# Third layer of a graph network: eight gathered groups summed ahead of the dense products, x loaded and split in five pieces

## The chip, the cores and the metric

The kernel runs on one core of a Trainium2 chip. The metric is the device time of one execution in microseconds (us); the state of a measurement is the median of several executions. The engines of the core are called PE (TensorE, matmuls), PEld (its weight loads), DVE (VectorE), ACT (ScalarE), POOL (GpSimd) and SP (SyncE, which here only issues DMAs).

## The reference

Four layers of a graph neural network over 3125 nodes of 128 features and 100000 edges (sorted by destination), each with a residual sum and a layer norm. The change is in the last one, which the reference numbers 3 (counted from 0 in its names, L3):

```python
def _L3_gnn_ref(x, W_rel, W_self_w, W_self_b, edge_index, edge_type):
    n = x.shape[0]
    out = x @ W_self_w.T + W_self_b
    src = edge_index[0]
    dst = edge_index[1]
    h = jnp.einsum('nd,rdo->rno', x, W_rel)
    msg = h[edge_type, src]
    agg = jax.ops.segment_sum(msg, dst, num_segments=n)
    deg = jax.ops.segment_sum(jnp.ones_like(dst, dtype=x.dtype), dst, num_segments=n)
    deg = jnp.maximum(deg, 1.0)[:, None]
    out = jax.nn.relu(out + agg / deg)
    return out
...
x = _layernorm(x + _L3_gnn_ref(x, L3_gnn_W_rel, L3_gnn_W_self_w, L3_gnn_W_self_b, edge_index, edge_type_8), axis=-1)
```

The kernel sums first and multiplies afterwards: for every node and each of the eight edge types it adds up the rows of x of the edges that end there (the tile `by_type`, 128 features by 8 types by 3200 node columns), and a later stage multiplies these sums by `W_rel`. The stage that makes `by_type` is the one that the change touches.

## The kernel before

The stages run one after another, with a barrier of all engines between them. The function `typed_sum` is one stage, from about 2934 to 3612 us of the profiled execution; after it `combine_layer` multiplies by the weights and stores the output.

The 100000 edges are cut into 261 groups of 384 (three chunks of 128). The edges of one group end in a window of 16 nodes, so a group contributes a block of 128 features by 8 types by 16 nodes, 128 columns, to `by_type`. There are two ways to make such a block.

**Dense groups** (the first 92, in 23 quads of 4). A table of counts (`type_codes`, made earlier, two bits for each type and source node) says how often each of the 3200 nodes is the source of an edge of each type and target. For each quad, DVE takes the digit of one type out of the codes (`take`, L1785, eight per quad), ACT casts it to bf16 into `whole` (L1772, eight per quad, two slots in turn), and PE multiplies all of x by it: 25 node tiles times 3 bf16 parts of x, that is 75 matmuls of 512 columns (L1872) into the PSUM tile `product`. The three parts `x_part` come from `split` (L781 to L784: cast, subtract, cast, subtract), once, at the head of the stage. x is first loaded into `rows_x`, which is a view of the second slot of `whole`, so in the trace the load and the split are named `whole<-x`, `x_part<-whole` and `whole<-whole,x_part`.

**Gathered groups** (the other 169). POOL issues three indirect DMAs per group (L1756, 507 in all), each of which fetches 128 rows of x by their index into one of `RING = 6` buffers `rows`. DVE makes a one-hot tile `hot` from type and target (`make`, L1792, three instructions per group, `UN = 3` buffers). PE multiplies `rows` by `hot` in fp32 into a PSUM tile `sums` (`sum_rows`, L1861, three matmuls in the program, six passes in the trace). DVE adds the result to `by_type` at the window (`add_gathered`, L1801).

POOL may issue group k once PE has summed group k - 6; PE may sum group k once its `hot` is made, its rows have landed and DVE has added group k - 3.

What sets the order is written out by hand. On PE, the table `after` says behind which of the 575 node tiles (23 quads of 25) each gathered group is summed; it spreads the 169 groups evenly over all 575, so a quad has seven or eight of them, at a place that shifts from quad to quad. On DVE the order within quad q is a loop over s: take digit s of quad q + 1, add the s-th gathered group of quad q, make the one-hot of the group three later; at s = 2 the four blocks of quad q - 1 are added first. PE waits at the head of each quad for all eight casts of that quad (L1867 in the listing), and before the first one for the whole split of x. At the head of the stage the loop on DVE is:

```python
            make(0)
            for r in range(TYPES):
                take(0, r)
                if r < UN - 1:
                    make(r + 1)
            dve.wait_ge(x_loaded, 16)
            split(step, nc, lambda j: x_part[:, :, j, :], rows_x, rows_x).then_inc(x_split, 1)
```

The load of x is one DMA of 1.6 MB on SP's queue, between the loads of the codes of the first and of the second quad.

## Time and profile before

| | us |
|---|---|
| median of three executions | 3717.75 |
| the three executions | 3717.75, 3718.02, 3706.87 |
| the profiled execution, its own time | 3713.05 |
| its span, from first to last instruction | 3711.3 |
| the stage `typed_sum` in it | about 2934 to 3612 |

The profile is that of one execution. In a timeline, each row has the start of an instruction (or of several alike, merged) from the beginning of the span, its length, engine, source line, what it writes and reads, and in brackets how long its engine had been idle and what ended this. "issue" is idle time in which the engine waited for nothing that the profile shows. The time outside the span is 3713.05 - 3711.3 = 1.75 us.

### The profile page before, as it was taken

To read this page: it belongs to the slowest core of one execution; us is meant where nothing else is said; L and a number is where in the kernel's file an instruction comes from. 1 tells how busy PE (TensorE), PEld (TensorE's weight loads), DVE (VectorE), ACT (ScalarE), POOL (GpSimd) and SP (SyncE) were. 2 spreads that over 40 slices of the span, in tenths; PEclk is the share of its full clock that TensorE was granted. 3 is DMA by queue.
4 is the path that set the end of the run, shared out by engine and by line. 5 is a ranking of instruction groups with operands and counts; after the bars stand their busy time and mean duration, and the time that the engine had idled before them with its cause. 6 is when DMAs were issued, how large, how long until landed. Compare 5 with 4: busy or idle time off the path is not lost. (4 is left out here: it accounts for less than half of the span.)

```text
span 3711.3 us, 54273 instructions
## 1 busy us (share of the span) xinstructions
PE 2429.8 (65%) x14721; PEld 1488.4 (40%) x14804; DVE 2179.2 (59%) x7011; ACT 1477.5 (40%) x2008; POOL 1866.7 (50%) x1914
## 2 busy tenths in 40 slices
PE   3988789953664455455445004888886587888767
PEld 1444445531342242143123002666664354444436
DVE  7999754683870591294089327787875543443433
ACT  4965596350129508805920001222211244444421
POOL 2000000000377577677767753777776277777760
PEclk9999889986769759957965556998997599999998
DMA  0100000378451252153133112212121222222211
GB/s 32 72 19 2 12 7 0 80 176 113 117 164 23 67 164 50 24 158 90 13 99 93 24 18 58 53 52 53 53 53 47 62 64 68 66 65 64 69 45 42
DMA packets 221292, 234.86 MB, mean 63 GB/s; under 512 B 139537, under 2 KB 183066, under 8 KB 221018
## 3 DMA queue, kind: packets, MB, share of 16 engines
q1 hardware_dynamic: 161694, 154.77, 14.9%
q0 software_dynamic: 58944, 77.06, 9.5%
q8 instruction: 99, 1.62, 0.2%
q14 instruction: 171, 1.40, 0.1%
q10 hardware_dynamic: 384, 0.00, 0.0%
HBM read 191.85 MB, written 39.85 MB: 62 GB/s over the span
## 5 line engine op out<-in xcount | busy, mean ns | idle before, releaser
L1317 POOL DMA_INDIRECT rows<-ranked_rows,where x800 | 770.1, 963 | 250.6 <-issue 238.6
L1756 POOL DMA_INDIRECT rows<-x,source x507 | 511.3, 1008 | 227.3 <-issue 218.6
L1966 POOL DMA_INDIRECT rows<-x,spot x435 | 420.7, 967 | 177.1 <-issue 128.6
L1547 PE MATMUL keys<-diagonal,marks 128*128 128x128 bf16 x2500 | 320.1, 305 | 252.6 <-DVE found_in L1408 230.9
L1872 PE MATMUL product<-whole,x_part 128*128 128x512 bf16 x1671 | 411.2, 389 | 88.1 <-DVE x_part L784 44.6
L1772 ACT CAST whole<-weighted 128x1600 bf16<-128x1600 uint16 x184 | 276.5, 1524 | 368.0 <-DVE weighted L1785 367.8
L1119 POOL MEMSET a_diag<- 128x8 f32 x1 | 0.1, 105 | 771.0 <-POOLq L115 771.0
L1408 DVE MAX8 found_in<-keys 128x8 f32<-128x768 f32 (+1 forms) x400 | 378.3, 988 | 11.0 <-PE keys L1547 6.0
L1547 PEld LDWEIGHTS keys<-diagonal,marks 128*128 128x128 bf16 x2500 | 231.0, 135 | 342.0 <-DVE found_in L1408 261.1
L965 PE MATMUL acc<-hop_parts,adj 128*128 128x384 bf16 x1875 | 314.3, 332 | 25.7 <-DVE hop_parts L784 25.7
L1521 PE MATMUL rank<-below,minus_half 128*128 128x512 bf16 (+1 forms) x504 | 187.3, 372 | 213.4 <-ACT squares L1569 213.2
L1566 ACT ACTIVATE below<-score,their_scores 128x1664 bf16<-128x1664 f32 (+1 forms) x150 | 242.4, 1616 | 166.1 <-PE rank L1533 133.9
L1401 DVE SCALAR_TENSOR_TENSOR tied<-squares,later 128x128 bf16<-128x128 bf16 x75 | 22.0, 295 | 444.2 <-ACT squares L1569 444.1
L2011 DVE TENSOR_SCALAR hot_low<-keys_row,low,weight_part 128x128 bf16<-128x128 int16 x1044 | 277.9, 329 | 6.8 <-issue 6.8
L1872 PEld LDWEIGHTS product<-whole,x_part 128*128 128x128 bf16 x1725 | 171.3, 100 | 264.3 <-ACT whole L1772 48.4
L1801 DVE TENSOR_TENSOR by_type<-by_type,sums 128x128 f32 x169 | 48.7, 288 | 354.4 <-PE sums L1861 335.2
L505 DVE TENSOR_SCALAR hot_key<-keys_row,key 128x400 bf16<-128x400 int16 x783 | 246.8, 315 | 4.7 <-PE code_ps L572 1.9
L965 PEld LDWEIGHTS acc<-hop_parts,adj 128*128 x1875 | 185.9, 99 | 153.8 <-issue 35.7
L1569 ACT ACTIVATE squares<-below 128x1664 bf16<-128x1664 bf16 (+1 forms) x150 | 230.4, 1536 | 4.7
L2084 PE MATMUL count<-hot_key,hot_low 128*128 128x400 bf16 x1044 | 199.6, 337 | 17.4 <-DVE hot_low L2011 11.7
L559 PE MATMUL count<-hot_key,hot_low 128*128 128x400 bf16 x783 | 175.8, 333 | 47.7 <-DVE hot_low L507 20.8
L1603 ACT ACTIVATE ez<-e 128x40 f32<-128x40 f32 x20 | 4.7, 236 | 497.9 <-DVE e L1443 497.9
(297 smaller groups left out, 4644.1 us busy)
## 6 DMA issues: line engine op xcount, KB each, us to landing
marks<-edge_marks SPq DMA_DIRECT2D x100, 800.0 KB
edge_marks<-adj SPq DMA_DIRECT2D x25, 800.0 KB, 5.4
rows<-ranked_rows,where POOLq DMA_INDIRECT x800, 2.4
type_codes<-code SPq DMA_DIRECT2D x23, 400.0 KB, 2.4
weighted<-type_codes SPq DMA_DIRECT2D x23, 400.0 KB, 3.2
rows<-x,source POOLq DMA_INDIRECT x507, 2.6
rows<-x,spot POOLq DMA_INDIRECT x435, 2.5
score<-neighbour_scores SPq DMA_DIRECT2D x4, 832.0 KB, 4.6
```

Of the source, the lines that this page charges most:

```text
L505: nc.vector.tensor_scalar(hot_key[:, b, c, :], g.keys_row[:, 0:KEYS], key[:, n, c:c + 1], None, ALU.is_equal)
L965: ins = nc.tensor.matmul(acc[b][:, :], adj[:, k, ds((i * UN + b) * P, P)], h[hop % 2][:, k, :], start=(k == 0), stop=(k == TILES - 1))
L1317: pool.indirect_dma_start(rows[:, h % 2, t, k, :], None, att.ranked[h], bass.IndirectOffsetOnAxis(ap=where[:, h, t, k:k + 1], axis=0))\
L1408: nc.vector.max(found_in[:, n % 2, p * TOPK:(p + 1) * TOPK], keys[p % 2][:, 0:(b - a) * P])\
L1547: ins = nc.tensor.matmul(keys[p % 2][:, (c - a) * P:(c - a + 1) * P], marks[:, n % RING, c, :], diagonal[:, h % 2, c, :].bitcast(BF16), st ...
L1566: nc.scalar.activation(below[:, m % 2, 0:n], score[:, lo * P:hi * P], ACT.Sign, scale=-1.0, bias=att.theirs[:, t, h:h + 1]).then_inc(signe ...
L1569: nc.scalar.activation(squares[:, m % 2, 0:n], below[:, m % 2, 0:n], ACT.Square).then_inc(squared, 1)
L1756: pool.indirect_dma_start(rows[:, k % RING, c, :], None, x, bass.IndirectOffsetOnAxis(ap=cols["source"][:, n, c:c + 1], axis=0))\
L1772: nc.scalar.copy(whole[:, q % 2, :, :, r, :].rearrange("p t g w -> p (t g) w"), digit[r % 2].rearrange("p (a w) -> p a w", w=WIN)).then_in ...
L1872: ins = nc.tensor.matmul(product[q % 2][:, :], x_part[:, t, j, :], whole[:, q % 2, t, :, :, :].rearrange("p g r w -> p (g r w)"), start=(t ...
L1966: pool.indirect_dma_start(rows[:, j, c, :], None, x, bass.IndirectOffsetOnAxis(ap=spot[:, j, c:c + 1], axis=0))\
L2011: ins = nc.vector.tensor_scalar(hot_low[:, j % PLACES, c, part, :], g.keys_row[:, 0:P], cols["low"][:, ds(i * BATCH + j, 1), c], weight_pa ...
```

## The change

Three edits, all in `typed_sum`.

- The first eight gathered groups (`FIRST = 8`) leave the table `after`. PE sums them at the very head of the stage, before any product, and does not wait for the split of x first. The other 161 groups are spread over the 575 node tiles, which makes seven in every quad. DVE makes the first three one-hot tiles before anything else, and adds the eight groups, making eight more one-hot tiles, between the end of the split and the first quad's loop.
- x is loaded by five DMAs of five node tiles each (`load_pieces`, a function that other stages use), each with a semaphore of its own.
- The split is done in the same five pieces, each after one of the first five digits is taken; on PE the first quad waits for piece t // 5 only ahead of node tile t.

The number of dense groups, of gathers, of matmuls and of casts is the same. On DVE the split becomes 20 instructions in place of 4.

```diff
--- before.py
+++ after.py
@@ -1709,14 +1709,16 @@
 
     nc = g.nc
     RING, UN, SLOTS = 6, 3, 2
+
+    FIRST = 8
     width = TYPES * WIN
     gathers = list(range(DENSE_TYPED, GROUPS))
     N = len(gathers)
     STEPS = QUADS * TILES
 
     after = {}
-    for k in range(N):
-        after.setdefault(min(-(-(k + 1) * STEPS // N), STEPS) - 1, []).append(k)
+    for k in range(FIRST, N):
+        after.setdefault(min(-(-(k + 1 - FIRST) * STEPS // (N - FIRST)), STEPS) - 1, []).append(k)
     in_quad = [[k for st in range(q * TILES, (q + 1) * TILES) for k in after.get(st, [])] for q in range(QUADS)]
     with g.phase(gpsimd_transfers=True) as ctx:
         whole = g.sbuf(ctx, "whole", [P, SLOTS, TILES, QUAD, TYPES, WIN], BF16)
@@ -1730,7 +1732,8 @@
             "p (t d) -> p t d", d=D)
         product = [g.psum(ctx, "product", [P, 512], F32) for _ in range(2)]
         sums = [g.psum(ctx, "sums", [P, 512], F32) for _ in range(UN)]
-        x_loaded, x_split, vec = (g.sem(ctx, n) for n in ("x_loaded", "x_split", "vec"))
+        x_loaded = [g.sem(ctx, "x_loaded") for _ in range(TILES // PIECE)]
+        x_split, vec = g.sem(ctx, "x_split"), g.sem(ctx, "vec")
         taken, cast, multiplied = (g.sem(ctx, n) for n in ("taken", "cast", "multiplied"))
         code_in = [g.sem(ctx, "code_in") for _ in range(2)]
         hot_made, summed, added, tick = (g.sem(ctx, n) for n in ("hot_made", "summed", "added", "tick"))
@@ -1740,7 +1743,7 @@
         @block.sync
         def _(sp):
             sp.dma_start(code[0], g.codes[0:P, :]).then_inc(code_in[0], 16)
-            sp.dma_start(rows_x, x.rearrange("(t p) d -> p t d", p=P)).then_inc(x_loaded, 16)
+            load_pieces(sp, x, rows_x, x_loaded)
             for q in range(1, QUADS):
                 if q >= 2:
                     sp.wait_ge(taken, (q - 1) * TYPES)
@@ -1765,7 +1768,7 @@
             for q in range(QUADS):
                 for r in range(TYPES):
                     if r == 0 and q == 1:
-                        act.wait_ge(x_split, 1)
+                        act.wait_ge(x_split, TILES // PIECE)
                     if r == 0 and q >= 2:
                         act.wait_ge(multiplied, q - 1)
                     act.wait_ge(taken, q * TYPES + r + 1)
@@ -1813,13 +1816,18 @@
                     add(q * QUAD + j, product[q % 2][:, j * width:(j + 1) * width])
 
             step = Steps(dve, vec)
-            make(0)
+            for k in range(UN):
+                make(k)
             for r in range(TYPES):
                 take(0, r)
-                if r < UN - 1:
-                    make(r + 1)
-            dve.wait_ge(x_loaded, 16)
-            split(step, nc, lambda j: x_part[:, :, j, :], rows_x, rows_x).then_inc(x_split, 1)
+                if r < TILES // PIECE:
+                    a, b = r * PIECE, (r + 1) * PIECE
+                    dve.wait_ge(x_loaded[r], 16)
+                    split(step, nc, lambda j: x_part[:, a:b, j, :], rows_x[:, a:b, :], rows_x[:, a:b, :])\
+                        .then_inc(x_split, 1)
+            for k in range(FIRST):
+                add_gathered(k)
+                make(k + UN)
             for q in range(QUADS):
                 mine = in_quad[q]
                 for s in range(max(len(mine), TYPES)):
@@ -1827,7 +1835,7 @@
                         add_quad(q - 1)
                     if s < TYPES and q + 1 < QUADS:
                         if s == 0 and q == 0:
-                            dve.wait_ge(x_split, 1)
+                            dve.wait_ge(x_split, TILES // PIECE)
                         take(q + 1, s)
                     if s < len(mine):
                         add_gathered(mine[s])
@@ -1841,7 +1849,9 @@
         @block.tensor
         def _(pe):
 
-            count = 0
+            count = FIRST
+            for k in range(FIRST):
+                added_by["gathered", k] = k + 1
             for q in range(QUADS):
                 mine = in_quad[q]
                 for s in range(max(len(mine), TYPES)):
@@ -1862,12 +1872,15 @@
                                            start=(c == 0), stop=(c == CHUNKS - 1))
                 ins.then_inc(summed, 1)
 
-            pe.wait_ge(x_split, 1)
+            for k in range(FIRST):
+                sum_rows(k)
             for q in range(QUADS):
                 pe.wait_ge(cast, (q + 1) * TYPES)
                 if q >= 2:
                     pe.wait_ge(added, added_by["quad", q - 2])
                 for t in range(TILES):
+                    if q == 0 and t % PIECE == 0:
+                        pe.wait_ge(x_split, t // PIECE + 1)
                     for j in range(PARTS):
                         ins = nc.tensor.matmul(product[q % 2][:, :], x_part[:, t, j, :],
                                                whole[:, q % 2, t, :, :, :].rearrange("p g r w -> p (g r w)"),
```

On DVE, at the head of the stage, this stood before (L1792 makes a one-hot tile, L1785 takes a digit, L781 to L784 split, `by_type<-by_type,sums` adds a gathered group):

```order
L1792 TENSOR_SCALAR hot<-keys_row,typed 128x128 x3
L1785 TENSOR_SCALAR weighted<-weighted 128x1600
L1792 TENSOR_SCALAR hot<-keys_row,typed 128x128 x3
L1785 TENSOR_SCALAR weighted<-weighted 128x1600
L1792 TENSOR_SCALAR hot<-keys_row,typed 128x128 x3
L1785 TENSOR_SCALAR weighted<-weighted 128x1600 x6
L781 CAST x_part<-whole 128x25x128
L782 TENSOR_TENSOR whole<-whole,x_part 128x3200
L783 CAST x_part<-whole 128x25x128
L784 TENSOR_TENSOR x_part<-whole,x_part 128x25x128
L1785 TENSOR_SCALAR weighted<-weighted 128x1600
```

and this stands there now (L1795, L1788 and L1804 are the same three lines, renumbered):

```order
L1795 TENSOR_SCALAR hot<-keys_row,typed 128x128 x9
L1788 TENSOR_SCALAR weighted<-weighted 128x1600
L781 CAST x_part<-whole 128x5x128
L782 TENSOR_TENSOR whole<-whole,x_part 128x640
L783 CAST x_part<-whole 128x5x128
...
L783 CAST x_part<-whole 128x5x128
L784 TENSOR_TENSOR x_part<-whole,x_part 128x5x128
L1788 TENSOR_SCALAR weighted<-weighted 128x1600 x3
L1801 TENSOR_LOAD base_row
L1801 ISA x2
L1804 ISA
```

The split, once four instructions of all 25 node tiles, is five times four of five tiles, each four behind a digit; the nine one-hot instructions stand ahead, and one addition follows another with no digit between.

On PE, at the head of the stage, this stood before:

```order
L1872 MATMUL product<-whole,x_part 128x512 x12
L1861 MATMUL sums<-hot,rows 128x128 x3
L1872 MATMUL product<-whole,x_part 128x512 x9
L1861 MATMUL sums<-hot,rows 128x128 x3
L1872 MATMUL product<-whole,x_part 128x512 x12
```

and now:

```order
L1871 MATMUL sums<-hot,rows 128x128 x24
L1885 MATMUL product<-whole,x_part 128x512 x12
L1871 MATMUL sums<-hot,rows 128x128 x3
L1885 MATMUL product<-whole,x_part 128x512 x12
L1871 MATMUL sums<-hot,rows 128x128 x3
```

The 24 matmuls of eight groups stand ahead of the first product, and the first group inside the quad is the ninth.

On PE, around the border between the first and the second quad (75 products each; a row of products can hold the end of the one and the head of the next), this stood before:

```order
L1872 MATMUL product<-whole,x_part 128x512 x9
L1861 MATMUL sums<-hot,rows 128x128 x3
L1872 MATMUL product<-whole,x_part 128x512 x12
L1861 MATMUL sums<-hot,rows 128x128 x3
L1872 MATMUL product<-whole,x_part 128x512 x9
```

and now:

```order
L1885 MATMUL product<-whole,x_part 128x512 x9
L1871 MATMUL sums<-hot,rows 128x128 x3
L1885 MATMUL product<-whole,x_part 128x512 x12
L1871 MATMUL sums<-hot,rows 128x128 x3
L1885 MATMUL product<-whole,x_part 128x512 x12
```

Before, the row of 12 products in the middle holds the last three of the first quad (node tile 24) and nine of the second. Now the seventh group stands behind the last product of the quad, and the 12 products that follow all belong to the next quad; this is so at every border.

## Rows read from the trace of the kernel before

**Rows 1.** The page, engines: busy us (share of the span) and instructions

```profile
PE 2429.8 (65%) x14721; PEld 1488.4 (40%) x14804; DVE 2179.2 (59%) x7011; ACT 1477.5 (40%) x2008; POOL 1866.7 (50%) x1914
```

**Rows 2.** Groups by line, 2930 to 3615 us: count, busy us, mean ns, idle before

```profile
L1756 POOL DMA_INDIRECT rows<-x,source x507 | 511.3, 1008 | 227.3 <-issue 218.6 <-PE sums L1861 8.4 <-DMA rows<-x,source 0.3
...
L1785 DVE TENSOR_SCALAR weighted<-weighted 128x1600 uint16<-128x1600 uint16 x184 | 104.6, 575 | 7.7 <-ACT whole L1772 4.1 <-DMA weighted<-type_codes 3.5
```

**Rows 3.** Waits from 2930 to 3615 us: who waited for whom, total, times, longest

```profile
PE sums L1861 <- DMA rows<-x,source: 72.8, 93, 2.2
...
PE product L1872 <- ACT whole L1772: 40.6, 16, 3.1
...
POOL rows L1756 <- PE sums L1861: 8.4, 14, 4.4
```

**Rows 4.** POOL's gathers alone: ns min/median/max, first and last start; time to landing

```profile
L1756 POOL DMA_INDIRECT rows<-x,source x507: 940/945/4252, 2934.8 to 3603.4; - x169
...
DMA to landing us min/median/max: 2.4/2.6/7.7
```

**Rows 5.** Timeline, end of the stage: start, length, engine, line, what, idle before

```profile
3603.41 0.94 POOL L1756 DMA_INDIRECT rows<-x,source  x1 [0.30 <-issue]
...
3607.27 0.91 PE L1861 MATMUL sums<-hot,rows 128*128 128x128 f32 x6 [2.17 <-DMA rows<-x,source]
...
3611.98 0.29 DVE L1801 TENSOR_TENSOR by_type<-by_type,product 128x128 f32 x1 [0.46 <-DVE by_type L1801]
```

**Rows 6.** Timeline, head of the stage: the split, POOL's gathers, PE's first product and sum

```profile
2951.99 3.49 DVE L782 TENSOR_TENSOR whole<-whole,x_part 128x3200 f32<-128x3200 f32 x1
2952.18 4.12 POOL L1756 DMA_INDIRECT rows<-x,source  x1 [0.30 <-issue]
2955.52 3.48 DVE L783 CAST x_part<-whole 128x3200 bf16<-128x3200 f32 x1
2956.61 0.94 POOL L1756 DMA_INDIRECT rows<-x,source  x1 [0.30 <-issue]
...
2959.04 3.49 DVE L784 TENSOR_TENSOR x_part<-whole,x_part 128x3200 bf16<-128x3200 f32 x1
2959.10 4.25 POOL L1756 DMA_INDIRECT rows<-x,source  x1 [0.30 <-issue]
...
2962.99 4.59 PE L1872 MATMUL product<-whole,x_part 128*128 128x512 bf16 x11 [44.56 <-DVE x_part L784]
...
2963.66 0.94 POOL L1756 DMA_INDIRECT rows<-x,source  x1 [0.30 <-issue]
...
2967.41 0.83 PE L1861 MATMUL sums<-hot,rows 128*128 128x128 f32 x6
...
2969.04 0.94 POOL L1756 DMA_INDIRECT rows<-x,source  x1 [4.43 <-PE sums L1861]
```

**Rows 7.** POOL's gathers by stretch: from:to, length, busy (count), PE clock, DMA share, GB/s

```profile
3038.00:3092.00 54.00, 41.21 (x43) 0.97 0.22 60
...
3362.00:3416.00 54.00, 41.57 (x41) 0.97 0.24 65
```

**Rows 8.** Timeline of PE, in the second quad and around the fourth's end

```profile
2993.51 0.83 PE L1861 MATMUL sums<-hot,rows 128*128 128x128 f32 x6
...
2996.76 0.83 PE L1861 MATMUL sums<-hot,rows 128*128 128x128 f32 x6
...
2999.38 0.83 PE L1861 MATMUL sums<-hot,rows 128*128 128x128 f32 x6
...
3060.58 0.91 PE L1861 MATMUL sums<-hot,rows 128*128 128x128 f32 x6 [0.88 <-DMA rows<-x,source]
...
3065.24 3.20 PE L1872 MATMUL product<-whole,x_part 128*128 128x512 bf16 x9 [3.10 <-ACT whole L1772]
3068.23 1.46 PE L1861 MATMUL sums<-hot,rows 128*128 128x128 f32 x6
3069.51 2.12 PE L1872 MATMUL product<-whole,x_part 128*128 128x512 bf16 x9
```

## The prediction

> **What bounds the kernel now.** The page gives no engine the whole span: POOL is busy 50% of it, PE 65% [rows 1]. The stages run one after another, so only the stage `typed_sum` matters here, and I read it in four views. The groups by line show 507 gathers on POOL with 511.3 us of work and 227.3 us of idle time before them; 218.6 of this is "issue", time in which POOL waited for nobody (69 us of it ahead of the first gather), and 8.4 us is for PE's sums [rows 2]. The waits say the other half: PE waited 93 times, 72.8 us in all, for gathered rows to land, and 40.6 us in 16 pieces for the cast of a quad; POOL waited 14 times for PE, and a single wait holds 4.4 of the 8.4 us, the other 13 being the usual 0.30 us gap [rows 3]. So POOL's row of gathers, from 2934.8 to 3603.4 us [rows 4], sets the length, and the end shows it: last gather at 3603.41, last sum waits for it and starts at 3607.27, the last of five additions starts at 3611.98 [rows 5]. What ends the stage sooner must make POOL's row shorter.
>
> From the nineteenth gather to the last, POOL takes (3603.41 - 2969.04) / 488 = 1.300 us each [rows 5, 6]. A gather that meets nothing takes 1.25 (0.94 and the 0.30 gap).
>
> **The wait of POOL at the head goes.** POOL's buffers hold six groups, so gather 19 needs the first sum. Before, this sum stands behind four node tiles of products, which stand behind the split: the first product starts at 2962.99, the first sum at 2967.41, and gather 19 at 2969.04 after 4.43 us of idle time [rows 6]. Without the wait it would start at 2963.66 + 0.94 + 0.30 = 2964.90. Now the first sum comes as soon as three gathers have landed, some 2934.8 + 3 x 1.25 + 2.6, about 2941, twenty microseconds before it is needed. Gain: 4.1 us.
>
> **The split in pieces.** Two gathers of the head took 4.12 and 4.25 us in place of 0.94; both began just inside a subtraction of the split (L782, L784, 3.49 us each) and ended 0.82 us after it. Beside the cast between them (L783, 3.48 us) a gather took 0.94 [rows 6]. The two subtractions thus cost POOL 3.18 + 3.31 = 6.5 us. Now there are ten of 3.49 / 5 = 0.70 us. If POOL starts a gather every 1.25 us, one of them falls into such a subtraction with a chance of 0.70 / 1.25 = 0.56 and is late by half of it, 0.35: 0.2 us each, 2.0 for ten. The bounds are 0, if each slips between two starts, and 7.0, if each holds a start back for all of its 0.70. Net gain 4.5 us (between -0.5 and 6.5). I take the middle case, since nothing ties the pieces to POOL's starts.
>
> The Trainium skill has the rule behind this, SBUF — State Buffer, section "SBUF: two separate sides": VectorE and GpSimd share one pair of ports under an exclusive lock, and a VectorE instruction with two SBUF inputs, or in a two-port mode, shuts GpSimd out for the whole instruction. By that rule the two long subtractions hold POOL back, as the rows show, and a cut into five bounds each delay by one short piece.
>
> So gather 19 should start at 2969.0 - 4.1 - 4.5, about 2960.4, and all later ones 8.6 us sooner.
>
> **The load of x in five DMAs** costs SP four more issues, and nothing on the path: the digits of quad 0 and four pieces of the split lie ahead of the last piece, and DVE's head has room until group 3's buffer is wanted (gather 28, about 2972). By sums of durations DVE needs 20 split instructions of 0.70 and eight digits of 0.57, some 19 us plus gaps, from about 2939 on, so it begins to add at about 2961.
>
> **Eight groups ahead.** PE's products now begin when the eighth group has landed and been summed: gather 24 starts at 2960.4 + 5 x 1.30 = 2966.9, lands 2.6 later [rows 4], the sum takes 0.7, so 2970.3 against 2962.99. This is 7.3 us later, hidden as long as PE still waits for POOL afterwards, which the next sum decides.
>
> **Seven groups in every quad.** The pace of POOL for a quad is 21 x 1.300 = 27.3 us. PE's own work: 12 products and a sum take 2996.76 - 2993.51 = 3.25 us, 9 and a sum 2.62 [rows 8]; so a product is 0.21 and a sum about 0.7, and 75 products and six sums are 16.2 + 4.0 = 20.2 us. The seventh sum now stands behind the last product of each quad, and on DVE the last digit of the next quad stands behind the addition of this seventh group. So at every border PE must wait for sum, addition, one-hot, digit and cast. From the start of such a sum to the next quad's first product, before took 3065.24 - 3060.58 = 4.66 us, of which PE idled 3.10 since three products still stood between [rows 8]. Now it idles about 3.9. Behind that gap the clock was at the lower of its two levels (1.2 against 2.4 GHz): nine products and a sum took 3069.51 - 3065.24 = 4.27 us in place of 2.62, 1.65 more [rows 8]. I charge it at every border: 20.2 + 4.7 + 1.65 = 26.5 us a quad, and 24.9 where the clock stays up. Both are under 27.3. PE falls behind at each border and has caught up when the seventh group lands, with 0.8 us to spare. In between it lags: the first group of a quad is summed 4.66 + 2.6 + 1.65 = 8.9 us after the last one of the quad before, and lands after 3.9, so PE is 5 us late there. POOL is stopped only by a lag of about 17 us (six groups of 3.9, less the 6 from a group's first gather to its landing).
>
> **The tail** is as before: the last group stands behind the last product, then one addition and four of the last quad. Nothing changes in it.
>
> **Sum:** 3713.05 - 4.1 - 4.5 = 3704.4 us against the profiled execution's own time. That execution lies 4.7 us under the median of the three (3717.75), which would give 3709.1. I put the forecast between, at 3707. About 0.3% (11 us) is what a measurement of this kernel can tell from no change; the gain of 8.6 us is 0.23% and lies just under it.
>
> **Rivals.**
>
> PE becomes the bound (slower). Place: the border of each quad. Price: every us by which a quad of PE exceeds 27.3, 22 times. For it: the margin is only 0.8 us, PE now idles longer at each border than the 3.10 us in which the low clock followed, and all 22 borders have it where 16 waits stood before. Against: the charge for the clock is already laid on every border. If the low clock lasted twice as long, a quad would take 28.15 us, 22 x 0.85 = 18.7 more, less 8.6: 3723. It turns slower from 27.3 + 8.6 / 22 = 27.7 us on. Chance 0.12.
>
> POOL's pace changes. The gathers between meet DVE's digits (184, 0.575 us each [rows 2]) and one-hots, which lengthens some of them from 0.94 to 1.3. Before, two stretches of 54 us had 43 and 41 gathers, 1.256 and 1.317 us each [rows 7]. As every quad now has the same pattern, the meetings may repeat in all 23 quads, on the lucky or on the unlucky side. Lucky: 488 x (1.300 - 1.256) = 21 us less, 3683 with the rest. Unlucky: 488 x 0.017 = 8 more, which eats the gain: 3713. For it speaks only the regularity; against it, that waiting and lagging sums alternate within a quad as before. Chances 0.15 and 0.08.
>
> The head frees less. If the short subtractions hold POOL up each time (7.0 us), or x lands in pieces too late for DVE, only 3.6 us are left: 3709.5 against the profile. For it: DVE now has 20 dependent instructions there. Chance 0.13.
>
> The Trainium skill has a rule on the load, DMA: Bandwidth & Descriptors, on the cost of one transfer: about 2.0 us fixed in each DMA, besides the bytes. By that, as an estimate, five pieces in a strict row would have 8 us more of fixed cost than one, and DVE's head would end later; this would belong to the last rival.
>
> **How the numbers follow.** The forecast's case (3702 to 3711) has 0.52, the rivals 0.12, 0.15, 0.08 and 0.13. The forecast and the smaller gain lie within 0.3%, unless the scatter of the executions (11 us among three) lifts or sinks them over the bound. I give faster by over 0.3% 0.32 (the lucky pace, and a good third of the forecast's case), within 0.3% 0.58, slower by over 0.3% 0.10. The range goes from 3690, which takes in about half of the lucky side, to 3720, short of PE as the bound.
>
> **What would show it.** In the changed kernel's timeline: no wait of POOL for sums beyond 0.30 us; gather 19 near 2960 if the stage begins at the same place; gathers beside L782 and L784 of at most about 1.7 us; PE's first product near 2970. In the waits: PE still waits for gathered rows, fewer and shorter, and waits for the cast 22 times, near 3.9 us each. From gather 19 to the last one, 488 steps in about 634 us. It is wrong if POOL's waits for PE come back in mid-stage (PE bound), if the last sums do not wait for the last gather, or if those 488 steps take under 625 or over 645 us.

## The result, and the profile after

| | before | after |
|---|---|---|
| median of 14 executions each, us | 3714.86 | 3702.68 |
| lowest to highest | 3706.87 to 3721.59 | 3700.16 to 3707.05 |
| ratio to before, with its 95% interval | | 0.9967 (0.9959 to 0.9976) |
| span of the profiled execution | 3711.3 | 3701.2 |

The change took 12.2 us off the median, 0.33%, a little over what can be told from no change. The time lies inside the range of the prediction, 4.3 us under its value, and the gain is 12.2 us where 8.6 were worked out. Of the prediction's three outcomes it is the one that was given 0.32, faster by over 0.3%; within 0.3% was given 0.58, and the interval takes in both.

The waits from 2920 to 3610 us, of the changed kernel (who waited for whom: us in total, times, longest); they answer to [rows 3]:

```profile
PE product L1885 <- ACT whole L1775: 82.7, 22, 3.8
...
PE sums L1871 <- DMA rows<-x,source: 35.7, 15, 25.3
...
POOL rows L1759 <- PE sums L1871: 8.2, 27, 0.3
```

POOL has no wait left above the usual gap of 0.30 us; the 4.4 us is gone. PE's waits for gathered rows fell from 93 to 15, and 25.3 of their 35.7 us are the one wait ahead of the very first sum. PE's waits for the cast, 16 with 40.6 us before, are 22 with 82.7 us, one at every border of two quads.

The head of the stage, timeline (start, length, engine, line, what, idle before); it answers to [rows 6]:

```profile
2935.80 0.98 POOL L1759 DMA_INDIRECT rows<-x,source  x1 [69.00 <-issue]
...
2941.47 0.82 DVE L782 TENSOR_TENSOR whole<-whole,x_part 128x640 f32<-128x640 f32 x1
2942.25 0.94 POOL L1759 DMA_INDIRECT rows<-x,source  x1 [0.30 <-issue]
...
2943.18 0.82 DVE L784 TENSOR_TENSOR x_part<-whole,x_part 128x640 bf16<-128x640 f32 x1
2943.50 1.32 POOL L1759 DMA_INDIRECT rows<-x,source  x1 [0.30 <-issue]
...
2945.12 0.94 POOL L1759 DMA_INDIRECT rows<-x,source  x1 [0.30 <-issue]
2945.25 0.82 DVE L782 TENSOR_TENSOR whole<-whole,x_part 128x640 f32<-128x640 f32 x1
...
2958.99 1.26 POOL L1759 DMA_INDIRECT rows<-x,source  x1 [0.30 <-issue]
...
2968.93 2.75 PE L1885 MATMUL product<-whole,x_part 128*128 128x512 bf16 x12
```

Gather 19 starts at 2958.99, which is 23.19 us behind the first gather; before it was 2969.04 - 2934.80 = 34.24. That is 11.05 us sooner. The short subtractions take 0.82 us each, and only one of the ten holds up a gather: that at 2943.50 began inside L784 and took 1.32 us, 0.38 more, again ending 0.82 us behind it. The gather at 2942.25 began in the last 0.04 us of L782 and took its 0.94. All the rest slipped by, the one at 2945.12 by 0.13 us, because a piece and its digit on DVE take 3.79 us (2945.25 to 2949.04) and three gathers, the third of them lengthened a little by the digit, take 3.79 us too (2945.12 to 2948.91). Once behind, POOL's starts keep falling into the same places.

The end of the stage, timeline; it answers to [rows 5]:

```profile
3590.86 0.95 POOL L1759 DMA_INDIRECT rows<-x,source  x1 [0.30 <-issue]
...
3594.79 0.83 PE L1871 MATMUL sums<-hot,rows 128*128 128x128 f32 x6
...
3599.77 0.29 DVE L1804 TENSOR_TENSOR by_type<-by_type,product 128x128 f32 x1 [0.46 <-DVE by_type L1804]
```

The sum of the last group starts at 3594.79, 3.93 us behind the start of the last gather, with no wait in its row. Where this sum does wait for its rows, it starts 3.86 us behind that gather in the kernel before ([rows 5]) and 3.65 to 3.66 in five of the kernels below. So PE comes late here, but by 0.3 us at most. From the first gather to the last addition the stage takes 3599.77 - 2935.80 = 664.0 us; before it took 3611.98 - 2934.80 = 677.2. Of the 13.2 us between them 11.05 are the head, 2.5 lie between gather 19 and the last one (631.87 us in place of 634.37), and 0.3 go back at the end. The span is only 10.1 us shorter, since in this execution the stage began 1.0 us later and what follows it took 2.1 us longer.

A quad in the second half of the stage, PE alone, timeline; it answers to [rows 8]:

```profile
3485.55 0.83 PE L1871 MATMUL sums<-hot,rows 128*128 128x128 f32 x6
3490.14 5.28 PE L1885 MATMUL product<-whole,x_part 128*128 128x512 bf16 x12 [3.76 <-ACT whole L1775]
3495.23 0.85 PE L1871 MATMUL sums<-hot,rows 128*128 128x128 f32 x6
3495.92 2.75 PE L1885 MATMUL product<-whole,x_part 128*128 128x512 bf16 x12
3498.51 0.83 PE L1871 MATMUL sums<-hot,rows 128*128 128x128 f32 x6
...
3512.86 0.83 PE L1871 MATMUL sums<-hot,rows 128*128 128x128 f32 x6
3517.43 5.28 PE L1885 MATMUL product<-whole,x_part 128*128 128x512 bf16 x12 [3.75 <-ACT whole L1775]
```

From the first product of one quad to that of the next it is 3517.43 - 3490.14 = 27.29 us, and PE waits for no gathered row in between. The border, from the start of the last sum to the next product, takes 4.59 us. Behind it 12 products take 3495.23 - 3490.14 = 5.09 us in place of 2.59 (3498.51 - 3495.92 in the same quad): 2.5 us, not 1.65, is what the lower clock level costs here. The granted clock of this quad is 0.88. It is not so at every border: the quad from 3245.43 to 3272.20 has the same wait and a granted clock of 0.94, and takes 26.77 us. The granted clock of the stage's second half, 3300 to 3590 us, before and after (from:to, length, then busy us and count of PE, PEld, DVE, ACT, POOL, then clock, DMA share and GB/s):

```profile
3300.00:3590.00 290.00, 229.85 (x1175) 127.06 (x1199) 116.10 (x417) 117.44 (x78) 222.36 (x223) 0.98 0.23 62
```

```profile
3300.00:3590.00 290.00, 252.31 (x1256) 142.55 (x1255) 118.25 (x419) 119.70 (x80) 221.74 (x225) 0.88 0.24 64
```

So in the second half of the stage PE's row and POOL's row are level, at 27.3 us for a quad: 21 gathers of 1.295 are 27.2.

### The profile page after: what moved, and what is told of

It is laid out like the page before. It is cut to its first block and busy times, and to the rows that moved or that the text cites. A ratio compares the mean times of both kernels' runs of the same rounds, so it can differ in the third digit from the quotient of the medians.

```text
span 3701.2 us, 54378 instructions
## 1 busy us (share of the span) xinstructions
PE 2452.4 (66%) x14803; PEld 1504.1 (41%) x14804; DVE 2182.5 (59%) x7027; ACT 1477.3 (40%) x2008; POOL 1854.5 (50%) x1914
## 3 DMA queue, kind: packets, MB, share of 16 engines
q0 software_dynamic: 58944, 77.06, 10.1%
## 5 line engine op out<-in xcount | busy, mean ns | idle before, releaser
L1759 POOL DMA_INDIRECT rows<-x,source x507 | 501.8, 990 | 223.2 <-issue 215.0
L1885 PE MATMUL product<-whole,x_part 128*128 128x512 bf16 x1725 | 444.8, 411 | 82.7 <-ACT whole L1775 82.7
L1521 PE MATMUL rank<-below,minus_half 128*128 128x512 bf16 (+1 forms) x525 | 196.1, 374 | 222.5 <-ACT squares L1569 222.5
L1804 DVE TENSOR_TENSOR by_type<-by_type,sums 128x128 f32 x169 | 48.7, 288 | 339.8 <-PE sums L1871 317.0
```

Of the source, the lines that this page charges most:

```text
L1759: pool.indirect_dma_start(rows[:, k % RING, c, :], None, x, bass.IndirectOffsetOnAxis(ap=cols["source"][:, n, c:c + 1], axis=0))\
L1885: ins = nc.tensor.matmul(product[q % 2][:, :], x_part[:, t, j, :], whole[:, q % 2, t, :, :, :].rearrange("p g r w -> p (g r w)"), start=(t ...
```

## Experiments

The theory going in: POOL's row of gathers is the bound, and the gain has two parts, its wait for the first sum (4 us) and the long subtractions (6.5 us less what the short ones cost). The rivals: that eight groups ahead, or seven in every quad, help in themselves; and that PE is by now the bound, or holds POOL to its own rhythm. In what follows, "the head" is the time from the first gather to gather 19, and "the row" the time from there to the last gather; both are read from POOL's rows in each kernel's timeline. The kernels were measured in three sets, and each ratio is to the kernel before in the same set. Its median was 3709.09 us beside the first four (pieces only, x whole, last digit early, thin digits), 3715.75 us beside the next four (one group ahead, both at once, the same kernel again, 28 quads with early digits) and 3719.34 us beside the last two (four groups ahead, 28 quads alone). Microseconds of different sets don't compare. The changed kernel's ratio is 0.9967 in the measurement above and 0.9965 in the second set.

### One part at a time

**No group ahead, x in pieces.**

```diff
-    FIRST = 8
+    FIRST = 0
```

> The changed kernel with FIRST = 0: x loaded and split in five pieces, no group ahead of the products, 169 groups spread over all node tiles as before. Theory (POOL's row of gathers is the bound, and the split only matters by way of POOL's wait for the first sum): the first sum still stands behind four node tiles of products, which wait for all eight casts, so gather 19 starts about where it did before, 34 us behind the stage's first gather, after a wait that is longer than 4.4 us (about 11 us, as the gathers ahead of it are no longer held up). Time as before: ratio 0.999 to 1.001. Rival (the short subtractions are worth 6.5 us on their own): ratio 0.998.

Measured: 3711.56 us, ratio to before 1.0007 (0.9997 to 1.0016). Gather 19, POOL's row in the timeline:

```profile
2967.07 0.94 POOL L1759 DMA_INDIRECT rows<-x,source  x1 [11.41 <-PE sums L1871]
```

The head takes 34.03 us as before. What the shorter subtractions save, POOL waits: 11.41 us in place of 4.43. Pieces alone are worth nothing that shows, and the theory's figures hold.

**Eight groups ahead, x whole.**

```diff
-            load_pieces(sp, x, rows_x, x_loaded)
+            sp.dma_start(rows_x, x.rearrange("(t p) d -> p t d", p=P)).then_inc(x_loaded, 16)
...
-                if r < TILES // PIECE:
-                    a, b = r * PIECE, (r + 1) * PIECE
-                    dve.wait_ge(x_loaded[r], 16)
-                    split(step, nc, lambda j: x_part[:, a:b, j, :], rows_x[:, a:b, :], rows_x[:, a:b, :])\
-                        .then_inc(x_split, 1)
+            dve.wait_ge(x_loaded, 16)
+            split(step, nc, lambda j: x_part[:, :, j, :], rows_x, rows_x).then_inc(x_split, 1)
```

> The changed kernel with x loaded by one DMA and split by four whole instructions again, eight groups still ahead. Theory: POOL's wait for the first sum is gone, but two gathers are held up by the long subtractions, about 3.2 us each. Gather 19 starts 30.1 us behind the first one (23.2 in the changed kernel, 34.2 before). The gain is 4.1 us of the head, plus the 2 or so that the later pace gave: ratio to before 0.998 to 0.999, 3709 to 3711 us. Rival (all of the gain comes from the eight groups ahead and the even seven per quad): ratio 0.9967, as the changed kernel.

Measured: 3703.52 us, ratio to before 0.9984 (0.9975 to 0.9993). POOL's rows of the head, timeline:

```profile
2948.18 3.56 POOL L1759 DMA_INDIRECT rows<-x,source  x1 [0.30 <-issue]
...
2954.53 4.25 POOL L1759 DMA_INDIRECT rows<-x,source  x1 [0.30 <-issue]
...
2960.34 0.94 POOL L1759 DMA_INDIRECT rows<-x,source  x1 [0.30 <-issue]
```

The wait is gone and the two held gathers are there, 3.56 and 4.25 us. Gather 19, the last row, starts 29.91 us behind the first. So the eight groups ahead give 34.24 - 29.91 = 4.3 us, and the pieces, once these are there, 29.91 - 23.19 = 6.7 us more: together the 11.0 of the head. Not all of the 6.7 us are the subtractions: seven gathers beside the digits ahead of the split take 1.12 to 1.31 us here, some 1.3 us more than the gathers beside digits in the changed kernel, which has the digits spread between the pieces. The pieces are worth their price only with groups ahead. The ratios agree within their intervals of some 3 us to either side: 0.0016 of 3715 us is 5.9 us, and the changed kernel, measured in another set, has 0.0017 more, 6.3 us.

**One group ahead.**

```diff
-    FIRST = 8
+    FIRST = 1
```

> The changed kernel with one group ahead of the products in place of eight (168 groups spread over all node tiles, seven or eight per quad, at shifting places as before; x in five pieces). Theory (the gain is POOL's wait for the first sum and the long subtractions; eight groups buy nothing over one): gather 19 starts 23 to 24 us behind the first one, the ratio to before is that of the changed kernel, 0.996 to 0.998. The waits for the cast fall to some 16 to 18, since only five or six borders have a sum on the last node tile. Rival (seven in every quad, or the eight ahead, are what helps): ratio 0.999 or more.

Measured: 3716.11 us, ratio to before 0.9999 (0.999 to 1.0008). I had expected the whole gain; none shows. The timeline of POOL shows where it went:

```profile
2956.07 0.94 POOL L1759 DMA_INDIRECT rows<-x,source  x1 [0.30 <-issue]
2965.00 0.94 POOL L1759 DMA_INDIRECT rows<-x,source  x1 [7.99 <-PE sums L1871]
```

The head takes 23.26 us, as in the changed kernel, but gather 22, the first of the next group, waits 7.99 us for the second sum. That one now stands behind the first four node tiles, whose products start at 28.38 us because they need all eight casts. The ring of six lets POOL go one group further with each group summed ahead. So one group moves the wait by one group and takes about one group's gathers off it: with no group ahead it was 11.41 us, here it is 7.99. At gather 22 this kernel is 3.0 us ahead of the kernel before (35.00 us behind the first gather in place of 38.01), which is less than the median can show.

**Four groups ahead.**

```diff
-    FIRST = 8
+    FIRST = 4
```

> The changed kernel with four groups ahead of the products (165 spread over the node tiles, seven or eight per quad at shifting places). With one ahead, POOL's wait had only moved: gather 22 waited 8.0 us for the second sum, which stood behind the first four node tiles of products. Theory (each group ahead pushes the first sum behind the products one group further, 3.9 us of POOL's row, and three or four are enough): group 10 would need the fifth sum at 38.8 us behind the first gather and has it at about 34, so POOL has no wait; gather 19 at 23 to 24 us, ratio to before 0.996 to 0.998. Rival (it takes the eight, with seven sums in every quad): 0.999 or more.

Measured: 3703.55 us, ratio to before 0.996 (0.9947 to 0.9974), the gain of the changed kernel. The head takes 23.25 us and POOL has no wait. The quads hold seven or eight groups at shifting places here, and the products begin at 28.70 us, as before. So neither the eight nor the seven per quad are needed: what counts is that POOL's ring never runs full until the products have let the next sum through.

### How near PE is to the bound

**The last digit early.**

```diff
-                    if s < TYPES and q + 1 < QUADS:
+                    if s < TYPES - 1 and q + 1 < QUADS:
...
                         take(q + 1, s)
+                        if s == TYPES - 2:
+                            take(q + 1, s + 1)
```

> The changed kernel, with the last digit of the next quad taken ahead of the addition of the seventh group in place of behind it, so that PE's wait for the cast at each border (22 waits of 3.76 us in the changed kernel) should go, and with it the low clock behind it. Theory (POOL is the bound, PE only keeps up): the waits for the cast fall from 83 us to under 10, the granted clock of the stage rises to about 1.0, PE's waits for gathered rows come back (50 to 100 us), and the time stays within 0.05%, at most 1 us less, the lag of the last sum behind its landing. Rival (PE, with 27.3 us for a quad, is the bound of the second half, and POOL is held to PE's rhythm by the digits and one-hots that DVE does in it): POOL's row gets shorter too, ratio to the changed kernel under 0.998.

Measured: 3700.58 us, ratio to before 0.9979 (0.9969 to 0.9989), no better than the changed kernel's 0.9967. The waits and the clock of 3300 to 3590 us:

```profile
PE sums L1873 <- DMA rows<-x,source: 100.4, 99, 24.3
...
PE product L1887 <- ACT whole L1775: 28.8, 22, 1.7
```

```profile
3300.00:3590.00 290.00, 242.61 (x1220) 131.86 (x1244) 117.48 (x418) 118.51 (x79) 222.05 (x224) 0.96 0.23 63
```

PE is free again: its waits for the cast fall from 82.7 to 28.8 us (not to under 10; 1.3 us a border is left, since the last two casts still run when the seventh sum starts), it waits 99 times for gathered rows, and the clock rises from 0.88 to 0.96. POOL's row does not get shorter, 637.3 us. With PE free, POOL is the bound, and the rival that POOL only follows PE falls.

**Thin digits.** Here the digits of all quads but the first are taken over 16 of 1600 columns.

```diff
-                nc.vector.tensor_scalar(digit[r % 2], code[q % 2], 2 * r, 3, ALU.logical_shift_right,
+                m = CODES if q == 0 else 16
+                nc.vector.tensor_scalar(digit[r % 2][:, 0:m], code[q % 2][:, 0:m], 2 * r, 3, ALU.logical_shift_right,
```

> The changed kernel, with the digits of all quads but the first taken over 16 of 1600 columns only (the dense products of 22 quads are of stale digits; this part of the computation is left out). It takes away most of what shuts POOL out. Theory (POOL is the bound): the gathers take about 1.26 us each in place of 1.295, some 17 us less over 488, but PE's quad only falls from 27.3 to about 26.8 us (digit 0.5 us shorter at the border), so PE takes over as the bound at 22 x 0.5 = 11 us less: ratio to the changed kernel about 0.997, with PE never waiting for gathered rows and a lag behind POOL that grows. Rival (POOL's pace does not hang on the digits): gathers stay at 1.295, time within 0.1%.

Measured: 3690.54 us, ratio to before 0.9952 (0.9934 to 0.9971), 0.9985 of the changed kernel's, 5.6 us where 11 were expected. The changed kernel's 0.9967 lies inside this interval, so the 5.6 us are not clear of noise; the waits below don't hang on them. POOL's wait in the waits of 2925 to 3620 us, and a quad of PE in the timeline:

```profile
POOL rows L1759 <- PE sums L1872: 19.7, 41, 1.4
```

```profile
3399.09 5.30 PE L1886 MATMUL product<-whole,x_part 128*128 128x512 bf16 x12 [3.35 <-ACT whole L1775]
3404.18 1.26 PE L1872 MATMUL sums<-hot,rows 128*128 128x128 f32 x6
3405.27 2.75 PE L1886 MATMUL product<-whole,x_part 128*128 128x512 bf16 x12
...
3426.38 4.02 PE L1886 MATMUL product<-whole,x_part 128*128 128x512 bf16 x9 [3.34 <-ACT whole L1775]
```

The gathers between run at 1.25 to 1.26 us, PE falls behind until the ring is full, and from gather 379 on, at 3406.22, POOL waits once in every quad, up to 1.4 us. PE is the bound. But its quad takes 3426.38 - 3399.09 = 27.29 us, as in the changed kernel, although the wait at the border is 0.4 us shorter: the low clock lasts longer behind it, through the 12 products and into the sum (3405.27 - 3404.18 = 1.09 us in place of 0.69). What a shorter border gains, the clock takes back. The granted clock of this quad is 0.88, as in the changed kernel. Two earlier quads of this kernel, from 3046.54 and from 3072.81, with waits of 3.35 and 3.34 us too but granted clocks of 0.94 and 0.91, took 26.3 us; from 3099.09 on all take 27.2 to 27.4. That is why the 11 us fell short.

**Both at once.** The two edits above in one kernel (thin digits again, that part left out).

> Both edits of the two earlier kernels at once: the digits of all quads but the first over 16 columns only (dense products of 22 quads of stale digits, that part is left out), and the last digit ahead of the addition of the seventh group. Alone, the first left PE as the bound at 27.3 us a quad, and the second left POOL as the bound at 1.306 us a gather. Theory (POOL's and PE's rows are level in the changed kernel, so that neither helps alone): both together let the stage follow POOL at 1.26 to 1.27 us, 12 to 18 us less than the changed kernel, ratio to it 0.995 to 0.997, PE waits for gathered rows, POOL never for PE. Rival (PE stays at 27.3 us a quad whatever its borders cost): no better than the thin digits alone, which were 0.9985 of the changed kernel.

Measured: 3676.96 us, ratio to before 0.9894 (0.9879 to 0.9909), 0.9932 of the 3702.12 us of the changed kernel in the same set, 25 us less, more than the 12 to 18 expected. The row is 612.84 us, 1.256 us a gather. Waits of 2925 to 3620 us:

```profile
PE sums L1874 <- DMA rows<-x,source: 88.7, 96, 25.2
```

PE waits 96 times for POOL. The early digit alone gave nothing, the thin digits alone 5.6 us that are not clear of noise, both together 25: two rows that are level hide each other. It also prices the digits: the changed kernel has 1.295 and 1.302 us a gather in its two profiles, so (1.295 - 1.256) x 488 = 19 to (1.302 - 1.256) x 488 = 22 us of POOL's row is what the digits cost by holding gathers up.

### What scatters

**The same kernel again.**

> The changed kernel once more, on the same chip as the others of this set, to see what of its profile comes back. Theory (the pace of POOL is set by which of DVE's instructions its gathers meet, and these differ a little from execution to execution): gather 19 again starts 23.0 to 23.5 us behind the first, without a wait; the 488 steps behind it take 630 to 637 us; PE's quads settle at 27.3 us with waits for the cast of 3.76 us. Rival (the pace of 1.295 us belongs to this kernel's order): 631.9 us to within 0.5.

Measured: ratio 0.9965 (0.9951 to 0.9979), head 23.58 us, row 635.34 us, against 631.87 in the first profile. The kernels without a wait in POOL's row have rows of 631.9, 635.3 (the same kernel), 633.7 (x whole), 637.3 (last digit early) and 640.4 us (four ahead), with no order in them that the medians show. So the 2.5 us that the changed kernel's row was shorter lie within the scatter of one execution, and the 11 us of the head are the gain: 0.3% of 3715 us, where the medians have 0.33%. In this second profile the last sum starts 5.77 us behind the last gather, 2.1 us late by the 3.65 us of the sums that wait, so the stage takes 669.7 us, 7.5 less than before. PE's lag eats part of the head there.

### A faster version

If PE's borders are free, PE has room, and POOL's work can be moved to it: each dense quad more takes 12 gathers away.

```diff
-QUADS, QUAD = 23, 4
+QUADS, QUAD = 28, 4
...
-                    if s < TYPES and q + 1 < QUADS:
+                    if s < TYPES // 2 and q + 1 < QUADS:
...
-                        take(q + 1, s)
+                        take(q + 1, 2 * s)
+                        take(q + 1, 2 * s + 1)
```

> The changed kernel with 28 quads of dense groups in place of 23 (112 dense groups, 149 gathered), and the digits of the next quad taken two at each of the first four additions, so that all casts are done before a quad ends. Theory (POOL is the bound, a gathered group costs it 3.9 us, PE has the room as soon as its borders are free): 20 groups less are 60 gathers less, 78 us off POOL's row; the first stage, where the trace of before has 30 plain groups against 27 with codes in 40 us, gives back about 3 us. Stage about 588 us in place of 664; ratio to before 0.977 to 0.981, about 3635 us. PE would need 28 x 19.7 = 552 us for its part, so both rows are nearly level again. Rival (PE's borders or the low clock come back as the bound at 27.3 us a quad): 28 x 27.3 = 764 us, slower than before, 3800 us.

Measured: 3631.1 us, ratio to before 0.9775 (0.9761 to 0.9788). Windows of the stage, 2970 to 3520 us:

```profile
2970.00:3520.00 550.00, 543.71 (x2903) 303.64 (x2902) 264.83 (x883) 316.24 (x216) 422.63 (x419) 1.00 0.25 69
```

PE is busy 543.7 of 550 us, with a granted clock of 1.00, and POOL never waits for it: both rows are full. The stage takes 594.7 us where about 588 were expected, with 1.317 us a gather. No wait for a cast is left. To see what the early digits do in it, the same number of quads without them:

```diff
-QUADS, QUAD = 23, 4
+QUADS, QUAD = 28, 4
```

> The changed kernel with 28 quads of dense groups in place of 23 and nothing else: the digits of the next quad stay where they are, one behind each addition. Five groups stand in a quad, so the last three digits are taken behind the last addition. Theory (the border of a quad is what keeps PE from taking more dense groups): the waits for the cast grow from 3.8 to some 6.5 to 8 us at 27 borders, a quad takes PE 16.2 + 4 x 0.7 + 7.5 + 2.5 = 29 us, the stage about 830 us in place of 665, POOL waits for PE's sums in mid-stage, ratio to before 1.04 to 1.05. Rival (the gain of the 28 quads with early digits, 0.9775, comes from the smaller number of gathers alone): ratio about 0.98.

Measured: 3830.45 us, ratio to before 1.0301 (1.0282 to 1.032). Waits of 2930 to 3750 us:

```profile
POOL rows L1759 <- PE sums L1871: 185.3, 38, 9.9
...
PE product L1885 <- ACT whole L1775: 144.8, 27, 6.7
```

Now POOL waits 185.3 us for PE, which waits 144.8 us at its 27 borders. The stage takes 3732.2 - 2939.0 = 793 us where 830 were expected. From the first product of the second quad to that of the last it is 3706.76 - 3000.63 = 706.1 us for 26 quads, 27.2 each in place of the 29 that I had summed: the wait at the border shrinks from 6.6 to 4.0 us as the place of the last sum in the quad shifts. The same 28 quads are 2.3% faster or 3.0% slower than before by the place of the digits alone.

## Why the prediction came out right, point by point, and the two steps that missed

- **What bounds the kernel.** Right for the kernel before: whatever did not shorten POOL's row gave nothing (the pieces alone, 1.0007). For the changed kernel it is only half of it: PE's row is level with POOL's in the second half of the stage. The text named "the last sums do not wait for the last gather" as a sign of being wrong, and that sign is there, though it costs at most 0.3 us in the one profile and 2.1 in the other.
- **The wait of POOL at the head goes, 4.1 us.** Right: 4.3 with x whole.
- **The split in pieces, 4.5 us net.** The direction was right, the size not. The term was mis-sized: ten short subtractions were charged 2.0 us, and they cost 0.38 (in the second profile two gathers were held, by 0.37 and 0.47). I took starts that nothing ties to the pieces; but three gathers and one piece last nearly the same, and POOL, once held, stays between the subtractions. The cost lies near the lower bound of 0, not in the middle that was chosen, although with 0.82 us each the pieces were longer than the 0.70 that I had divided out. Against x whole, the pieces give 6.7 us, just above the stated bounds of -0.5 to 6.5. Some 1.3 us of that are gathers beside digits, a term that the prediction's sum for the head does not have. The port rule of the Trainium skill (SBUF — State Buffer, "SBUF: two separate sides") fits what shut POOL out. By the same rule the engine that comes second waits, and this the rows don't show: the subtraction at 2945.25 began 0.13 us behind a gather and neither of the two took longer. The runs decide here: only gathers that start inside a subtraction are held, and end 0.82 us behind it.
- **Gather 19 8.6 us sooner.** It was 11.05 (10.7 in the second profile), which is most of the 3.6 us by which the forecast fell short of the measured gain.
- **The load in five DMAs costs nothing on the path.** Right: DVE waited 0.72 us for the first piece (1.2 in the second profile) and for none of the others. The fixed cost of each DMA, which the prediction takes from the Trainium skill (DMA: Bandwidth & Descriptors), did not add up on the path: the last of the five loads was issued at 2939.1 and took at most 6.4 us to land, so all were there 9.7 us behind the first issue, where the one load of x before took 11.8.
- **Eight groups ahead.** The products start 33.13 us behind the first gather, 4.9 later than before, where 7.3 were forecast; hidden, as said.
- **Seven groups in every quad.** The step that failed. The prediction put a quad of PE at 26.5 us and POOL's at 27.3, with "0.8 us to spare", and so had PE wait for gathered rows to the end. The charge for the lower clock level was mis-sized: in the last nine quads it costs 2.5 us, not 1.65, so a quad takes 27.3 and nothing is to spare. That it cost no more than 0.3 us at the end (2.1 in the second profile) is luck: had PE's quad come to 27.7, the rival "PE becomes the bound" would have been the result. The chance of 0.12 for it was too low for so thin a margin.
- **The rivals.** PE as the bound: close, as said. POOL's pace: it differs by some 9 us between profiles of kernels like this one, from 1.295 to 1.312 us a gather, between the lucky 1.256 and the unlucky 1.317. The head frees less: no, more.
- **The chances.** Faster by over 0.3% had 0.32 and within 0.3% had 0.58; the measured 0.33% is the outcome that was held less likely, though its interval (0.24% to 0.41%) takes in both. It came out so because the split gave 2.2 us more than was charged while PE's loss stayed small.

## What to carry to other kernels

A wait at the head of a stream with a ring of buffers goes only if enough of the consumer's work is brought ahead to cover the ring until the consumer is in step; bring one item and the wait moves by one item and is shorter by one (11.4 to 8.0 us here). When an edit evens out a pattern, look at what now happens at every border that happened at some before: here it used up PE's last slack with hardly a trace in the time. And when two engines are level, take cost off both at once before calling either of them free: alone the two edits gave about 0 and 6 us, together 25, and the room that showed was worth 2.3%.

## What the runs showed of the hardware

- A gather that POOL starts inside a subtraction of DVE with two operands in SBUF ends 0.82 us behind it, whether the subtraction takes 3.49 or 0.82 us (2951.99 + 3.49 against 2952.18 + 4.12 before; 2943.18 + 0.82 against 2943.50 + 1.32 in the changed kernel). One that starts 0.13 us ahead of the subtraction (2945.12 against 2945.25 in the changed kernel) takes its 0.94 us. Inside a cast of the same length (L783, 3.48 us) it takes 0.94 us too.
- The digits (0.57 us, one operand) hold gathers up as well, and also gathers that began ahead of them. Before, the gather at 2943.97 began inside the digit 2943.71 to 2944.29, took 1.13 us and ended 0.81 us behind it. With x whole, the gather at 2937.29 began 0.43 us ahead of the digit 2937.72 to 2938.30, took 1.12 us and ended 0.11 us behind it.
- Behind a gap in each quad the clock of TensorE fell to the lower level, and how long it stayed there made up for the length of the gap: once settled at a granted clock of 0.88, a quad took 27.29 us with a wait of 3.76 and with one of 3.35 us. In the kernel with 28 quads alone, quads with waits of 6.0 us (27.33 and 27.35 us, granted clock 0.87) and of 4.7 us (27.25 and 27.29 us, 0.88) settled there too. Why the same 27.3 us come out is not shown.
